# Moving the last expert pair, the router, and the gate work of one round within each engine's order

## The edit

On TensorE in round 14, `router(2)` comes after `expert_pair(3, 3)` and `sum_paired(26)` instead of ahead of both. On VectorE `logits(2)` and `gate_ranks(2)` move from behind the round's first scan to behind its second, and `gate_weights(2)` from ahead of the round's fourth scan to behind it and the multiplication that follows. On ScalarE `gate_exp(2)` moves from the start of the round to the place behind `exp_unit(60)`, just ahead of the gelus. On GpSimd the fifth diagonal tile is made one step later (step 29 for 28). Nothing is added or removed.

```diff
  # TensorE
-                if r == 14:
-                    router(2)
                 if r >= 11:
                     expert_pair(r - 11, 3)
                 if r in (5, 9, 13):
                     skip_sum(r // 4)
                 if r >= 1:
                     sum_paired(2 * r - 2)
+                if r == 14:
+                    router(2)
...
  # ScalarE
                 if r in (8, 10):
                     x2_high((r - 8) // 2)
-                if r == 14:
-                    gate_exp(2)
...
                 if r < 15:
                     exp_unit(4 * r + 4)
-                if r == 11:
-                    gate_exp(1)
+                if r in (11, 14):
+                    gate_exp((r - 8) // 3)
...
  # VectorE
-                if r == 14:
-                    logits(2)
-                    gate_ranks(2)
                 if r == 12:
                     gate_weights(1)
...
                 if r in (8, 10):
                     x2_low((r - 8) // 2)
+                if r == 14:
+                    logits(2)
+                    gate_ranks(2)
 
                 scan(4 * r + 2)
                 times_c(4 * r + 1)
...
+
+                scan(4 * r + 3)
+                times_c(4 * r + 2)
                 if r == 14:
                     gate_weights(2)
-
-                scan(4 * r + 3)
-                times_c(4 * r + 2)
...
  # GpSimd
-                if s in (20, 21, 24, 25, 28, 30):
-                    gate_diagonals((20, 21, 24, 25, 28, 30).index(s))
+                if s in (20, 21, 24, 25, 29, 30):
+                    gate_diagonals((20, 21, 24, 25, 29, 30).index(s))
```

## The program it belongs to

```python
x = layernorm(x + attn(x))
x = layernorm(x + ssm(ctx, x))            # y = scan(exp(delta*A), delta*u*B) summed with C, times silu(x)
logits = x @ router_w + router_b
p, idx = top_k(softmax(logits), 2)
gates = one_hot(idx) * (p / p.sum(-1))    # per token, 8 numbers, two of them not zero
e = gelu(x @ expert_w + expert_b)         # 8 experts
x = layernorm(x + sum_over_experts(gates * e) @ out_w + out_b)
```

## The kernel as it stood

| what | us |
| --- | --- |
| median of 3 runs (259.01 to 259.31) | 259.16 |
| the profiled execution's own time | 259.06 |
| its span in the trace | 257.2 |
| busy: VectorE (DVE) | 220.0 (86%) |
| busy: TensorE (PE) | 215.2 (84%) |
| busy: GpSimd (POOL) | 166.1 (65%) |
| busy: ScalarE (ACT) | 157.7 (61%) |
| round 14, the 16 matmuls of `router(2)` on the chain that ended last | 1.68, from 199.75 |
| round 14, VectorE: start of `logits(2)` to start of the following `mix` | 201.47 to 203.16 |
| round 14, GpSimd: idle before `gate_diagonals(4)`, until the gates came | 0.72, to 210.64 |

### One profiled run, no edit

One profiled execution on the slowest core, in us unless ns is written; L12 is line 12 of the kernel. 1 busy time (PEld: TensorE's weight loads), 2 busy tenths in 40 slices (PEclk: granted clock), 3 DMA queues, 4 the chain that ended last, 5 costly groups with the idle time before them and its releaser, 6 DMA issues.

```text
span 257.2 us, 3433 instructions
## 1 busy us (share of the span) xinstructions
PE 215.2 (84%) x1050; PEld 158.4 (62%) x1050; DVE 220.0 (86%) x402; ACT 157.7 (61%) x292; POOL 166.1 (65%) x155
## 2 busy tenths in 40 slices
PE   0897899927787898887879899978797999989992
PEld 0342247814464775764657697867685988878871
DVE  0399999997997999999998999999999598955863
ACT  1645599493784765766744676676778488614530
POOL 3336105996996988994995799684999269323002
PEclk9999869995999999999999999999999999999998
DMA  7991375264254473443415052304061300000001
GB/s 250 383 401 40 99 172 125 84 119 110 97 152 101 76 129 80 121 101 62 125 52 154 0 163 61 104 0 132 33 131 34 122 24 0 20 0 23 22 0 41
DMA packets 21244, 25.37 MB, mean 99 GB/s; under 512 B 1677, under 2 KB 19478, under 8 KB 20968
## 3 DMA queue, kind: packets, MB, share of 16 engines
q1 hardware_dynamic: 20328, 23.98, 34.4%
q10 hardware_dynamic: 898, 1.18, 1.4%
HBM read 23.96 MB, written 1.20 MB: 98 GB/s over the span
## 4 chain that ended last, share of the span: by engine, by line
PE 26%; DVE 19%; issue 5%; ACT 4%; POOL 2%; POOLq 0%; DVEq 0%; ACTq 0%
DVE psS L1056 5%; PE psA L567 3%; PE psA L568 3%; PE psS L390 3%; DVE prods L1065 3%; PE psA L574 3%; PE psS L587 3%; DVE s_wk L1195 2%; PE psA L565 2%; PE psA L430 2%; ACT psS L730 1%; PE psS L615 1%; DVE s_x L1105 1%; DVE s_wk L1193 1%; ACT L874 1%
## 5 line engine op out<-in xcount | busy, mean ns | idle before, releaser
L1340 POOL TENSOR_TENSOR dBu<-Bb,du 128x1024 f32<-128x1024 f32 x32 | 75.8, 2367 | 21.4 <-DVE psS L1056 20.0
L1056 DVE TENSOR_TENSOR_SCAN psS<-psS,dBu 128x512 f32<-128x512 f32 x64 | 78.0, 1221 | 2.4 <-ACT psS L730 2.1
L730 ACT ACTIVATE psS<-delta,aneg 128x256 f32<-128x256 f32 x128 | 55.2, 470 | 20.3 <-DVE prods L1065 20.0
L1065 DVE TENSOR_TENSOR prods<-psS,Cb 128x512 f32<-128x512 f32 x64 | 43.0, 674 | 0.0
L1350 POOL TENSOR_TENSOR psm<-prods 128x512 f32<-128x512 f32 x31 | 40.5, 1306 | 2.0 <-DVE prods L1065 2.0
L390 PE MATMUL psS<-psm,s_pkC 128*128 128x256 f32 x124 | 33.1, 391 | 4.3 <-POOL psm L1350 4.2
L390 PEld LDWEIGHTS psS<-psm,s_pkC 128*128 128x128 f32 x124 | 23.0, 194 | 9.6 <-POOL psm L1350 5.3
L1317 POOL TENSOR_SCALAR ve<-mv 128x1 f32<-128x1 f32 (+1 forms) x20 | 4.2, 211 | 33.6 <-DVE mv L1087 21.4
L567 PE MATMUL psA<-ew_hi,x2h 128*128 128x512 f32 x60 | 23.8, 397 | 0.0
L568 PE MATMUL psA<-ew_lo,x2h 128*128 128x512 f32 x60 | 23.6, 393 | 0.0
L574 PE MATMUL psA<-ew_hi,x2l 128*128 128x512 f32 x58 | 18.2, 395 | 0.0
(11 more groups left out here) (205 smaller groups left out, 466.7 us busy)
## 6 DMA issues: line engine op xcount, KB each, us to landing
Bb<-bc_rows SPq DMA_DIRECT2D x16, 512.0 KB, 6.8
Cb<-bc_rows SPq DMA_DIRECT2D x16, 512.0 KB, 5.4
prods<-in_ew SPq DMA_DIRECT2D x2, 512.0 KB, 8.1
s_xT<-in_xT SPq DMA_DIRECT2D x1, 1024.0 KB, 10.4
dBu<-in_ew SPq DMA_DIRECT2D x2, 512.0 KB, 11.1
s_x<-in_x SPq DMA_DIRECT2D x1, 1024.0 KB, 13.2
out<-th SPq DMA_DIRECT2D x8, 128.0 KB, 1.7
s_pkC<-in_pkC ACTq DMA_DIRECT2D x1, 577.5 KB, 4.4
```

The lines of the kernel that those rows point to most:

```text
L730: ins = act.activation(ring(i)[:, h * S:(h + 1) * S], delta[:, e, b * S:(b + 1) * S], ACT.Exp, scale=aneg[:, n:n + 1])
L1056: dve.tensor_tensor_scan(ring(i), ring(i), dBu[:, s % 2, j * 512:(j + 1) * 512], 0.0, ALU.mult, ALU.add).then_inc(scan_ok, 1)
L1065: dve.tensor_tensor(prods[:, s % 2, j * 512:(j + 1) * 512], ring(i), Cb[:, r % 2, (i % 4) * 512 % TOK:(i % 4) * 512 % TOK + 512], ALU.mult ...
L1340: pool.tensor_tensor(dBu[:, e, :].rearrange("p (j l) -> p j l", j=4), Bb[:, r % 2, :].rearrange("p (j l) -> p j l", j=4), du[:, e, b * S:( ...
```

## Measured

Change in run time: +1.1%.

The changed kernel takes 262.45 us, the median of four runs (261.98 to 263.27), beside 259.24 us for the kernel before (259.01 to 259.59): the ratio is 1.011, with a 95% interval of 1.0062 to 1.0159. The kernel became slower by about 3 us. The profiled executions were 261.98 us after and 259.06 us before, their spans 260.2 and 257.2 us. Some executions are slower at a lower granted TensorE clock (in the first experiment 264.43 us at 0.945, beside 261.84 us at 0.963); the medians and ratios leave these out.

What follows compares the result with a forecast made beforehand. The prediction took TensorE, busy from 198 to 227 us, to bound rounds 14 and 15. It summed 0 saved and about 0.2 us lost to 259.35 us, range 258.7 to 259.9 us.

Steps and rivals of the forecast that it cites:

- its one rival: Round 15: earlier second scan and GpSimd products remove waits hidden by busy TensorE; half of 1.7 us kept, 258.3 us; chance 0.16.
- The step that failed: Round 14, VectorE: logits and ranks, about 1.7 us, stand between second and third scan; third scan at most 0.1 us later.
- Diagonals and weights come in time.: After the moves, the gate weights and the diagonal tiles were expected in time; no size was given.
- the forecast 1.7 us of gain and its return inside the round: Round 14: tile 3's last gelu about 1.7 us earlier, second scan near 204.4 us; logits and ranks hand it back.
- The premise that TensorE bounds these rounds: Rounds 14 and 15: TensorE busy for all 29.00 us from 198 to 227 us; its work can be reordered, not shortened.
- The forecast loss: ScalarE, round 14: gates' 0.20 us exponential delays the first gelu about 0.3 us; TensorE stalls 0.2 to 0.3 us.

Runs made afterwards that it cites:

- the first experiment: The changed kernel, but GpSimd's product of step 30 waits until the ranks of round 14 are through: 261.84 us, 1.0071 of the kernel before.
- diagonals ahead: The changed kernel, but GpSimd makes the fifth diagonal tile ahead of the product of step 31: 260.89 us, 1.0041 of the kernel before.

## Looking back

### Why the prediction was wrong

The prediction was 259.35 us, a loss of about 0.2 us; measured were 262.45 us, 2.55 us above the upper end of its range (258.7 to 259.9 us). It gave a chance of 0.22 to a loss of over 0.2%, but named no way to one of this size; its one rival was a gain. In what follows, the stretch is the time from the first scan of round 14 to the last gating multiplication behind the scans.

**The main cause.** The change brought three groups of short VectorE operations beside GpSimd's products, pair sums and diagonals (tensor operations of 1.0 to 2.4 us), and operations of these groups that read two tensors from SBUF stood still until the GpSimd operation beside them ended. The subtraction in the ranks took 1.71 us instead of 0.17, the first operation of the gate weights 2.09 us instead of 0.38, and three additions of the expert mix 3.09 us instead of 1.53. With GpSimd's product held until the ranks were through, and the diagonals put ahead of the next product (below: both GpSimd edits), all else of the change in place, the kernel took 259.21 us (ratio to the kernel before 0.9974, 0.9935 to 1.0014), and the stretch was 29.50 us, against 29.54 before and 32.67 with the change. The other way round, the kernel before with nothing but one more GpSimd product in GpSimd's idle time took 262.93 us for 259.52; its subtraction took 4.44 us. The subtraction and the operations of the gate weights, where stretched, ended 0.02 to 0.04 us behind the GpSimd operation, and reductions with one input kept their 0.17 us beside the same product.

**The step that failed.** The prediction said of the logits and ranks, "about 1.7 us on VectorE", that they "now stand between the second and third scan", so that the third scan comes "at most 0.1 us later". It took a duration measured in one place to another. At the old place, behind the first scan, GpSimd was idle: its next product waited for the second scan to end (6.15 us idle). At the new place the ranks come right after the second scan, and that scan's end (205.38 us) is just what releases the product (205.55 us): the ranks were put where the GpSimd operation that stops them starts. The third scan came 209.09 - 207.85 = 1.24 us later (1.41 us, counted from the round's first scan), ScalarE's next factors and the gelus followed, and TensorE waited 1.2 us for a bank that a gelu frees, at the place where the prediction had forecast 0.2 to 0.3 us. The same step was missed a second time: the gate weights, now behind the fourth scan, meet the next product, which waits for this scan and a pair sum. The late weights delayed the mixing of tile 4, which then ran beside a pair sum and the sixth diagonals, and TensorE waited another 1.4 us for it.

**"Diagonals and weights come in time."** The weights did not. They were done at 215.22 us, where the kernel before had them at 210.56 us. Part of this is the third scan's delay and the new place behind the fourth scan; 1.71 us is the longer standing still of their first operation (2.09 us for 0.38), and it held up all that VectorE had to do behind it. The diagonals did come in time: they were done at 216.35 us, and TensorE read them from 216.50 us without a wait for them. With both GpSimd edits the weights were done at 212.22 us, later than before, and the stretch was no longer for it.

**What held.** TensorE's work was the same, and nothing was saved: the last gelu of tile 3 came earlier, the second scan started at 204.15 us as forecast (near 204.4), and the 2 us were given back at once by the ranks. With both GpSimd edits the second scan started 1.73 us earlier than before, the third 0.06 us earlier, and the stretch was the same, so the forecast 1.7 us of gain and its return inside the round are shown. The premise that TensorE bounds these rounds was right for the kernel before (busy for all of the 29.00 us from 198 to 227 us), but it gave only a lower bound: a saturated engine with the same work shows that the moves cannot gain, not that they cannot lose. VectorE's busy time grew by 5.2 us over the whole kernel (225.2 for 220.0 us), while the stretch grew by 3.13 us, and the chain of work that ended last now runs through VectorE for 23% of the span (19% before) and through TensorE for 20% (26% before). The mixing of tile 3 was stretched too, to 2.66 us, at no cost: the scan behind it still waited 2.03 us for its factors.

**The forecast loss.** The loss of 0.2 to 0.3 us for the small exponential of the gates, now ahead of the gelus, did not appear. With both GpSimd edits TensorE had no wait there, and the gelus started 14.35 us behind the round's first scan, as they did before (14.34). The exponential is there, at 210.44 us, and makes the step from ScalarE's factors to its gelus 2.32 us long for 2.19 us; but the third scan's multiplication ahead of it started 11.32 us behind the first scan for 11.44, and the two cancel.

**It could have been read before.** In the trace of the kernel before, the first operation of `mix` in round 11 takes 2.43 us, where its seven other instances take 0.34 to 0.39 us, beside a product of 2.39 us:

```profile
...
157.67 2.39 POOL L1340 TENSOR_TENSOR dBu<-Bb,du 128x1024 f32<-128x1024 f32 x1
...
157.78 2.43 DVE L1193 TENSOR_SCALAR s_wk<-s_xT,gates 128x256 f32<-128x256 f32 x1
...
```

A line whose longest instruction is seven times its shortest, with the same shape (2.43 us for 0.35 us), is the sign to look for. The place at issue had a smaller sign: the first operation of the gate weights in round 14 took 0.38 us in the kernel before and ended at 209.95 us, 0.03 us behind a product, where its three other instances took 0.16 to 0.17 us.

### What to carry to other kernels

When a VectorE operation with two SBUF inputs is moved, look at what GpSimd runs at the new place, and above all at what the instruction ahead of it releases on GpSimd; here the duration from the old place did not move along (0.17 us became 1.71 us). In this case a row's minimum and maximum for one shape (0.35 and 2.43 us) showed a collision, and VectorE's increase in busy time at the same 402 instructions (220.0 to 225.2 us) showed that the change had made some. Here the mending was done on GpSimd: starting two of its products about 2.2 and 0.9 us later, counted from the first scan of round 14, gave back all of the 3 us. Moving the VectorE operations instead was not tried.

### What the runs showed of the hardware that was not expected

In six of the traced collisions the VectorE operation had two SBUF inputs and 16 elements a partition; what differed was how much of the GpSimd operation was left when it started:

| kernel, operation | start, us | GpSimd operation ends, us | left, us | took, us |
| --- | --- | --- | --- | --- |
| before, first operation of the weights | 209.57 | 209.92 | 0.35 | 0.38 |
| product held, last operation of the weights | 213.50 | 215.39 | 1.89 | 1.92 |
| diagonals ahead, subtraction | 206.88 | 208.54 | 1.66 | 1.69 |
| changed, subtraction | 206.28 | 207.95 | 1.67 | 1.71 |
| changed, first operation of the weights | 212.52 | 214.59 | 2.07 | 2.09 |
| before with a product added, subtraction | 202.83 | 207.24 | 4.41 | 4.44 |

Each ended 0.02 to 0.04 us behind the GpSimd operation. An addition on 256 elements with two SBUF inputs (`s_x`, 1.29 us from 128.26 us in the kernel before, for 0.41 us at its shortest) ended 0.27 us behind a product. The scan's multiplication with C, with one tensor in PSUM and the other in SBUF, took 0.67 to 0.68 us in all 64 instances of the kernel before, 27 of which started while a product ran. A GpSimd operation on 2 elements a partition (`rs`, 0.76 us from 142.93 us in the kernel before) did not hold up a VectorE operation with two SBUF inputs beside it, which took its usual 0.29 us from 143.16 us. But one tensor input was not always a protection: the `tensor_scalar` on 128x256 elements from SBUF to SBUF took 2.43 us beside a product, as shown above, for 0.34 to 0.35 us in the six instances of that kernel that started with no product running; it ended 0.15 us behind the product. With both GpSimd edits it took 0.85 us in round 15, again to 0.15 us behind a product's end.
